# Two column attentions: first operands, near biases and constants moved into the projection phase ahead

## The diff under test

The tiles for qT, kT, v and the biases are now allocated around both blocks. The projection block stores the parts of the first quad's 32 rows ahead of the other 96, loads that quad's operands, loads the near biases of the first two quads, and fills the constants; the values go straight to the tile the products read. The bias vector is computed before q and k, its subtraction goes from VectorE to GpSimd, its two table loads go to ScalarE's queue. The four copies that spread the first quad's far bias go from GpSimd in the attention block to VectorE at the end of the projection block. The operands of the other three quads are still loaded in the attention block.

```diff
+BIASES = 2
+UNIT_ORDER = (1, 0, 3, 2)
...
+def tile_of(g, hh):
+    return 2 * g + hh // 2
+def load_near(sp, bias, bias_rows, g, hh, ready):
+    row = bias_rows[Q4 * g + hh, :]
+    sp.dma_start(bias[g % BIASES * Q4 + hh][:, FAR - 1:FAR + NEAR], bass.AP(row.tensor, row.offset + FAR - 1, [[1, P], [1, NEAR + 1]])).then_inc(ready, 16)
+def load_operand(eng, dst, dram, g, hh, D, ready):
+    h, base = Q4 * g + hh, HALF * (hh % 2)
+    eng.dma_start(dst[tile_of(g, hh)][base:base + NP3 * D, :], dram[:, h * D:(h + 1) * D, :]).then_inc(ready, 16)
+def spread_far(eng, bias, b):
+    return eng.tensor_copy(bias[b][:, 0:FAR - 1], bias[b][:, FAR - 1:FAR].broadcast_to([P, FAR - 1]))
...
+        def store_first(eng, n, dram, order):
+            eng.wait_ge(parts_ready[n], 3)
+            for j, p in enumerate(order):
+                eng.dma_start(dram[j, 0:FIRST, :], part[n][p][0:FIRST, :]).then_inc(first_stored[n], 16)
+        def load_first(eng, n, dst, dram):
+            eng.wait_ge(first_stored[n], 16 * NP3)
+            if n == 1:
+                eng.wait_ge(minus_ones, 2)
+            for hh in UNIT_ORDER:
+                load_operand(eng, dst, dram, 0, hh, D, first_loaded)
+        def store_others(eng, n, dram, order):
+            for j, p in enumerate(order):
+                eng.dma_start(dram[j, FIRST:E, :], part[n][p][FIRST:E, :]).then_inc(others_stored, 16)
         @block.sync
...
             if buckets is not None:
-                sp.dma_start(rb[:], rel_bias).then_inc(table_loaded, 16)
-                sp.dma_start(oh[:], onehot).then_inc(table_loaded, 16)
-            n_stored = 2 * NP3
-            sp.wait_ge(parts_ready[0], 3)
-            for j, p in enumerate(Q_PARTS):
-                sp.dma_start(q_parts[j], part[0][p][:]).then_inc(stored, 16)
+                sp.wait_ge(above_ready, 1)
+                sp.dma_start(vec_dram, above[:]).then_inc(vec_stored, 16)
+            store_first(sp, 0, q_parts, Q_PARTS)
             if buckets is not None:
-                sp.wait_ge(above_ready, 1)
-                sp.dma_start(vec_dram, above[:]).then_inc(stored, 16)
-                n_stored += 1
-            sp.wait_ge(stored, 16 * n_stored)
+                sp.wait_ge(vec_stored, 16)
+                for hh in UNIT_ORDER:
+                    load_near(sp, T.bias, vec_dram, 0, hh, near_loaded)
+            load_first(sp, 0, T.qT, q_parts)
+            store_others(sp, 0, q_parts, Q_PARTS)
+            if buckets is not None:
+                for hh in UNIT_ORDER:
+                    load_near(sp, T.bias, vec_dram, 1, hh, near_loaded)
+                sp.wait_ge(near_loaded, 16 * 2 * Q4)
+            sp.wait_ge(first_loaded, 16 * 2 * Q4)
+            sp.wait_ge(others_stored, 16 * 2 * NP3)
...
         def _(pe):
+            if buckets is not None:
+                pe.wait_ge(table_loaded, 32)
+                for g, bank in enumerate((2, 3, 6, 7)):
+                    pe.matmul(ps[0:heads, bank, :], rb[:], oh[:, g * BANK:(g + 1) * BANK], start=True, stop=True).then_inc(vec_done, 1)
             pe.wait_ge(loaded, 16 * n_loads)
...
                     pe.matmul(ps[:, 4 * n + g, :], w[:, n, :], S.xT[:, 1 + g * BANK:1 + (g + 1) * BANK], start=True, stop=True).then_inc(qk_done, 1)
-            if buckets is not None:
-                pe.wait_ge(table_loaded, 32)
-                for g, bank in enumerate((2, 3, 6, 7)):
-                    pe.matmul(ps[0:heads, bank, :], rb[:], oh[:, g * BANK:(g + 1) * BANK], start=True, stop=True).then_inc(vec_done, 1)
             for g in range(BANKS):
...
         def _(act):
+            if buckets is not None:
+                act.dma_start(rb[:], rel_bias).then_inc(table_loaded, 16)
+                act.dma_start(oh[:], onehot).then_inc(table_loaded, 16)
+                for g, bank in enumerate((2, 3, 6, 7)):
+                    act.wait_ge(vec_done, g + 1)
+                    act.activation(vec[:, g * BANK:(g + 1) * BANK], ps[0:heads, bank, :], ACT.Copy, scale=-1.0).then_inc(vec_ready, 1)
             act.wait_ge(nb_ready, 1)
...
                                    bias=nbq[:, n:n + 1], scale=scale if n == 0 else 1.0).then_inc(full_ready[n], 1)
-            if buckets is not None:
-                for g, bank in enumerate((2, 3, 6, 7)):
-                    act.wait_ge(vec_done, g + 1)
-                    act.activation(vec[:, g * BANK:(g + 1) * BANK], ps[0:heads, bank, :], ACT.Copy, scale=-1.0).then_inc(vec_ready, 1)
+            act.wait_ge(v_ones, 1)
             for g in range(BANKS):
                 act.wait_ge(v_done, g + 1)
-                act.activation(v_sb[:, 4 * g:4 * g + 4, :], ps[:, g, :].rearrange("p (t d) -> p t d", t=4), ACT.Copy)
-            act.wait_ge(parts_ready[1], 3)
-            for j, p in enumerate(K_PARTS):
-                act.dma_start(k_parts[j], part[1][p][:]).then_inc(stored, 16)
+                act.activation(T.v[:, 4 * g:4 * g + 4, :, 0:D], ps[:, g, :].rearrange("p (t h d) -> p t h d", t=4, d=D), ACT.Copy)
+            store_first(act, 1, k_parts, K_PARTS)
+            load_first(act, 1, T.kT, k_parts)
+            store_others(act, 1, k_parts, K_PARTS)
...
         @block.vector
...
             dve.drain().then_inc(nb_ready, 1)
+            for b in range(2):
+                dve.memset(T.kT[b][:], -1.0).then_inc(minus_ones, 1)
+            if buckets is not None:
+                for b in range(Q4):
+                    dve.memset(T.bias[b][:, FAR + NEAR:BIAS_COLS], 0.0)
             split(dve, 0)
             if buckets is not None:
-                dve.wait_ge(vec_ready, 4)
-                dve.tensor_scalar(above[:], vec[:], vec[:, 2 * L - 1:2 * L], None, ALU.subtract).then_inc(above_ready, 1)
+                for i, hh in enumerate(UNIT_ORDER):
+                    dve.wait_ge(near_loaded, 16 * 2 * Q4)
+                    spread_far(dve, T.bias, hh)
         @block.gpsimd
         def _(pool):
+            pool.memset(T.v[:], 1.0).then_inc(v_ones, 1)
+            for b in range(2, 4):
+                pool.memset(T.kT[b][:], -1.0)
+            if buckets is not None:
+                pool.wait_ge(vec_ready, 4)
+                pool.tensor_scalar(above[:], vec[:], vec[:, 2 * L - 1:2 * L], None, ALU.subtract).then_inc(above_ready, 1)
+                pool.drain()
             split(pool, 1)
...
-        def load_operands(eng, g):
-            for hh in UNIT_ORDER:
-                h, b = Q4 * g + hh, tile_of(g, hh)
-                if hh % 2:
-                    eng.wait_ge(minus_ones if b < 2 else other_minus_ones, b + 1 if b < 2 else b - 1)
-                for dst, dram in ((qT[b], operands[0]), (kT[b], operands[1])):
-                    eng.dma_start(dst[HALF * (hh % 2):HALF * (hh % 2) + AUG, :], dram[:, h * D:(h + 1) * D, :]).then_inc(qk_ready[b], 16)
...
                     sp.dma_start(qT[tile_of(g, hh)][base:base + 2, hf * BANK:(hf + 1) * BANK], least[2 * hh:2 * hh + 2, H % 2, :]).then_inc(rows_in, 16)
-            if bias_rows is not None:
-                load_bias(0)
             for g in range(1, QUADS):
-                load_operands(sp, g)
-                if bias_rows is not None and g < BIASES:
-                    load_bias(g)
+                load_operands(g)
             w, w_dram = w_out
             sp.dma_start(w, w_dram).then_inc(w_loaded, 16)
...
-            for b in range(2, 4):
-                pool.memset(kT[b][:], -1.0).then_inc(other_minus_ones, 1)
-            pool.memset(v[:], 1.0)
-            pool.drain()
-            pool.tensor_copy(v[:, :, :, 0:D], v_sb[:].rearrange("p t (h d) -> p t h d", d=D)).then_inc(v_ready, 1)
+            for b in range(4, heads // 2):
+                pool.memset(kT[b][:], -1.0).then_inc(minus_ones, 1)
             if bias_rows is not None:
+                parts(0)
                 for hh in range(Q4):
...
                 pool.drain()
-                zones(0)
-            for b in range(4, heads // 2):
```

More of the change, by code:

```diff
@@ L268, with head_projection_phase @@
 NP3 = len(Q_PARTS)
-def head_projection_phase(nc, S, name, wq, wk, wv, biases, v_sb, q_parts, k_parts, heads, buckets=None):
-    scale = -1.0 / float(np.sqrt(E // heads))
+Q4 = 4
+FAR = 6 * P
+NP_NEAR = 3
+NEAR = 2 * P
+HALF = 64
+BIASES = 2
[10 more added lines that the diff above has]
+    return eng.tensor_copy(bias[b][:, 0:FAR - 1], bias[b][:, FAR - 1:FAR].broadcast_to([P, FAR - 1]))
+def head_projection_phase(nc, S, name, wq, wk, wv, biases, T, q_parts, k_parts, heads, buckets=None):
+    D = E // heads
+    scale = -1.0 / float(np.sqrt(D))
     BANKS = L // BANK
+    FIRST = Q4 * D
     with ExitStack() as ctx:
@@ L286, in head_projection_phase @@
         loaded, qk_done, full_ready = sem("loaded"), sem("qk_done"), [sem("q_ready"), sem("k_ready")]
-        parts_ready, v_done, stored = [sem("q_parts"), sem("k_parts")], sem("v_done"), sem("stored")
-        nb_ready = sem("nb_ready")
+        parts_ready, v_done = [sem("q_parts"), sem("k_parts")], sem("v_done")
```

(55 more changed lines are left out.)

## The program it belongs to

```python
def _L0_attn_ref(x, wq, bq, wk, bk, wv, bv, wo, bo, rel_bias):
    ...
    scores = jnp.einsum('bhqd,bhkd->bhqk', q, k) / np.sqrt(HEAD_DIM)
    ...
    bucket_ids = relative_position_bucket(relative)
    bias = rel_bias[bucket_ids]
    bias = jnp.transpose(bias, (2, 0, 1))
    attn = jax.nn.softmax(scores + bias[None], axis=-1)
    out = jnp.einsum('bhqk,bhkd->bhqd', attn, v)
    out = out.transpose(0, 2, 1, 3).reshape(Bx, Lx, C)
    return jnp.einsum('blc,dc->bld', out, wo) + bo

def _L1_attn_ref(x, Wq, Wk, Wv, Wo):
    ...
    scores = jnp.einsum('bhqd,bhkd->bhqk', q, k) / jnp.sqrt(jnp.float32(HS))
    causal = jnp.tril(jnp.ones((SL, SL), dtype=bool))
    scores = jnp.where(causal, scores, jnp.float32(-jnp.inf))
    attn = jax.nn.softmax(scores, axis=-1)
    out = jnp.einsum('bhqk,bhkd->bhqd', attn, v)
    ...
```

## Where the time went without the edit

| what | value |
|---|---|
| device time, median of 3 | 3307.47 us (3214.82 to 3371.4) |
| time of the profiled execution | 3197.21 us |
| its span (slowest core) | 3195.3 us (cores from 3176.8) |
| TensorE busy | 2530.2 us (79%) |
| VectorE busy | 1955.9 us (61%) |
| ScalarE busy | 1756.1 us (55%) |
| GpSimd busy | 870.5 us (27%) |
| mean granted TensorE clock of that core | 0.855 |
| row scores of layer 0's attention (L1642) | 89.4 us busy, 39.9 us idle before them, 32.4 us of it until a DMA of kT |

### Its profile

How to read it: one execution, slowest core, us unless ns; L and a number is a source line. 1 busy time by engine, 2 the same in 40 slices (tenths; PEclk the granted TensorE clock), 3 DMA queues, 4 the chain that set the end, 5 groups by cost and what they waited for, 6 DMA issues and landing times. The chain is left out here.

```text
span 3195.3 us, 45526 instructions; the slowest of 8 cores (3176.8 to 3195.3 us)
## 1 busy us (share of the span) xinstructions
PE 2530.2 (79%) x13768; PEld 1646.8 (52%) x13768; DVE 1955.9 (61%) x5451; ACT 1756.1 (55%) x4270; POOL 870.5 (27%) x847
## 2 busy tenths in 40 slices
PE   4898588865994333899999999978548898989896
PEld 1223366651223222366666666656327777777775
DVE  3884577744633997377777777622335666666664
ACT  1686376732551223377777777622226777777773
POOL 4110554411000688000000000000036455555550
PEclk6899799975765566599999999989659999999997
DMA  5110100002000122111101101010020000000000
GB/s 97 19 8 1 65 1 1 1 3 80 2 1 17 53 79 79 42 29 29 28 15 29 29 22 28 1 53 4 14 79 2 27 28 15 21 15 28 8 1 4
DMA packets 73755, 84.87 MB, mean 27 GB/s; under 512 B 8525, under 2 KB 59642, under 8 KB 72314
## 3 DMA queue, kind: packets, MB, share of 16 engines
q1 hardware_dynamic: 70666, 76.71, 9.6%
q10 hardware_dynamic: 2592, 4.72, 0.4%
q0 software_dynamic: 256, 0.52, 0.1%
HBM read 56.71 MB, written 25.10 MB: 26 GB/s over the span
## 5 line engine op out<-in xcount | busy, mean ns | idle before, releaser
L580 PE MATMUL l2a_att_ps<-l2a_att_kT,l2a_att_qT 68*128 68x512 f32 (+3 forms) x1536 | 578.8, 517 | 17.3 <-DMA l2a_att_kT<-l2a_k_node 17.3
L580 PEld LDWEIGHTS l2a_att_ps<-l2a_att_kT,l2a_att_qT 68*128 68x128 f32 x1536 | 274.8, 199 | 231.5 <-issue 201.4
L654 ACT ACTIVATE l2a_att_other<-l2a_att_ps 128x512 f32<-128x512 f32 (+3 forms) x384 | 184.4, 489 | 242.5 <-PE l2a_att_ps L580 242.5
L715 DVE TENSOR_TENSOR l2a_att_s<-l2a_att_ps,l2a_att_other 128x512 f32<-128x512 f32 (+3 forms) x384 | 208.5, 555 | 154.4 <-ACT l2a_att_other L654 150.7
L720 DVE CUSTOM_DVE_ANT_0 l2a_att_s<-l2a_att_s,mask 128x128 f32<-128x128 f32 (+7 forms) x256 | 194.2, 759 | 34.1 <-issue 0.5
L550 POOL COPY l2a_att_weight<-l2a_weight 128x16 f32<-128x16 f32 x16 | 10.6, 664 | 690.3 <-PE l2a_att_ps L611 690.1
L643 ACT ACTIVATE l2a_att_s<-l2a_att_s,l2a_att_least 128x128 f32<-128x128 f32 (+7 forms) x256 | 197.4, 771 | 0.0
L1287 DVE CUSTOM_DVE_ANT_0 l3f_layers_s<-l3f_layers_ps,l3f_layers_mask 128x160 f32<-128x160 f32 x384 | 109.0, 321 | 142.8 <-PE l3f_layers_ps L1129 136.4
L1797 DVE CUSTOM_DVE_ANT_0 l0a_att_dump<-l0a_att_ps,l0a_att_bias 128x1024 f32<-128x1024 f32 x128 | 153.3, 1218 | 29.0 <-PE l0a_att_ps L1642 24.2
L1249 ACT ACTIVATE l3f_layers_s<-l3f_layers_s,l3f_layers_low 128x160 f32<-128x160 f32 x384 | 160.1, 418 | 15.1 <-DVE l3f_layers_low L1287 13.6
L1150 PE MATMUL l3f_layers_ps<-l3f_layers_v,l3f_layers_pT 128*128 128x64 f32 x768 | 141.6, 266 | 31.8 <-ACT l3f_layers_pT L1263 30.5
(11 more groups left out here) (569 smaller groups left out, 6428.3 us busy)
## 6 DMA issues: line engine op xcount, KB each, us to landing
l3f_layers_wqkv<-in_L_ffn_Wqkv SPq DMA_DIRECT2D x6, 1536.0 KB
l2a_q<-l2a_route_q_stage SPq DMA_DIRECT2D x8, 1024.0 KB
l2a_k<-l2a_route_k_stage SPq DMA_DIRECT2D x8, 1024.0 KB, 5.3
l2a_att_qT<-l2a_q SPq DMA_DIRECT2D x16, 512.0 KB
l2a_att_kT<-l2a_k SPq DMA_DIRECT2D x16, 512.0 KB
l2f_w<-in_L_ffn_W SPq DMA_DIRECT2D x2, 2048.0 KB
l3f_layers_wo<-in_L_ffn_Wo SPq DMA_DIRECT2D x6, 512.0 KB, 3.6
l0a_att_bias<-l0a_vec SPq DMA_DIRECT2D x16, 128.5 KB
```

Source lines behind the costliest of these rows:

```text
L580: mm = pe.matmul(banks[:, c, 0:w], qT[b][0:K, at:at + P], kT[b][0:K, c * L + k0:c * L + k0 + w], start=True, stop=True)
L654: act.activation(other[:, use % 2, 0:w], unit_banks(use)[:, 1, 0:w], ACT.Copy).then_inc(other_ready, 1)
L715: dve.tensor_tensor(x[:, k0:k0 + w], banks[:, 0, 0:w], other[:, use % 2, 0:w], ALU.min).then_inc(unit_read, 1)
```

## Timing with the edit

Run time stayed within half a per cent, up by 0.4%.

The changed kernel takes 3217.74 us where the kernel before takes 3205.93 us (medians of 14 executions each). In some executions of either kernel the cores of one die get a lower clock and the time is up to 6% longer, so the ratio is taken without them, the first three times before had a median of 3307.47 us, and the profiled execution of the changed kernel (cores 4 to 7 at a granted clock of 0.81 against 0.86) is read on core 0. The ratio is 1.004, with a 95% interval of 1.0023 to 1.0057: about 13 us slower, outside what the measurement leaves open. Stages are compared by the median over the eight cores.

The account below looks back on a forecast made before the run. The prediction took DMA latency and a block boundary as the bound where the change acts. About 6 us off layer 1 and 2 off layer 0 gave 8 us off 3307, hence 3300 us, range 3195 to 3335.

Parts of the forecast that it names:

- 24 us for eight near loads: Layer 0, projection block: eight near bias loads of 128.5 KB at 42 GB/s take about 24 us.
- from about 28 us: Layer 0: the time from which the prediction adds near loads, stores and copies up to 63 us.
- 8 for stores and operands not overlapped: Layer 0, projection block: 8 us added to the near loads' 24 for stores and operand loads that do not overlap.
- the block's end at 63 us and scores from 65: Layer 0: sum to 63 us, then 2 us of block start and constants; scores at 65 against 67.
- 3 us for the copies of the far bias: Layer 0, projection block's end: four copies of 0.82 us after the last near load, taken as 3 us.
- 6 us gained: Layer 1: row scores without a stop from about 745 us instead of 751.43, removing some 6 us.
- the block's end 13 us behind the first k store: Layer 1: projection block's end estimated at about 743 us; k stores were issued from 730.03 us before the change.
- Its terms (4, 3 and 2 us): Layer 1: storing 32 rows first about 4 us, four k loads of 96 KB 3 us, a landing 2 us.
- about 4 us: Layer 1, projection block: storing the first quad's 32 rows first takes about 4 us.
- a rate of about 150 GB/s at a DMA share of 0.40: Attention before the change: all quads' loads share this rate, so the first quad's 768 KB wait behind later quads.
- The way to the other side: Layer 0's projection held past 80 us by second-quad bias loads and later q, k; layer 1 late; 3320 us; no separate chance.
- a margin of 2 us in layer 0: Layer 0: scores without a stop at 65 us against 67, about 2 us removed.

## Looking back

### Why the prediction was wrong

It forecast 3300 us from 3307, 8 us or a quarter of a per cent faster. Measured was 0.4% slower, 3217.74 us against 3205.93. Its direction was wrong. Its range of 3195 to 3335 us held the time, but it was as wide as the spread of the three times before and says nothing for the reasoning.

**The main cause.** In layer 0 the change puts the near bias loads of two quads within the projection block (they load, for each head, 128 rows of the stored bias vector; a quad is four heads). The rows start 4 bytes apart in DRAM, and such a load is slow: 362 ns for a packet of 1028 bytes, 23 us of all 16 DMA engines for eight loads. Before, the second quad's loads were issued at 55.33 us in the attention block, and the row scores ran at 60.69 us and without a stop from 66.99 us without waiting for them. Now all eight stand in front of the scores, and they hold the stores and loads of k that the block must finish. With the second quad's four loads alone moved back behind the block, the ratio to the kernel before went from 1.004 to 0.9988 and layer 0's attention was done 12.9 us earlier, of 16.7 lost. With the rows of all eight loads 512 bytes apart, in the same places of the same queue, it was done 21.1 us earlier.

**Layer 0: the cost of the near loads was right, the sum around it was not.** The prediction had 24 us for eight near loads; the packets come to 23.2 us. The step that failed is what it put around them: start "from about 28 us", "8 for stores and operands not overlapped", hence the block's end at 63 us and scores from 65. The block ended at 81.0 us on core 0 and the scores ran from there, 18 us later than that sum: 9.5 by its start and 8.5 by its terms. Its 3 us for the copies of the far bias did no harm; they took 1.96 us and k's path ended after them.

- *The start.* The first near load was issued at 37.48 us, 9.5 us later than assumed. The bias vector now goes ahead of q and k: its eight table matmul pieces took 7.00 us, and its subtraction 5.45 us on GpSimd, where the kernel before had 2.05 on VectorE. With that order put back alone, the near loads were issued at 33.5 us, for the vector has to be computed, stored and read back in either order. Layer 0's attention was done only 3.4 us earlier and the kernel stayed at a ratio of 1.0039. So the order is a second, small part; the rest of the 9.5 us is in either order, and 28 us was too early for both (at 28.24 us the kernel before only issued the vector's store).
- *The 8 us.* From 37.5 to 81.0 it is 43.5 us; the prediction's terms add to 35. With 23.2 us of near packets, 20.3 us are left where it had 8 and 3. It added traffic as if every transfer could fill what the near loads left. But k is a chain of three links in one queue: store the first rows, load them when they have landed, store the rest. On core 0 the first stores took 21.25 us from issue until the loads could start, the loads 9.67 us to issue, the rest 6.14 us and about 6 to land. With the near rows 512 bytes apart the first link took 5.5 to 7.6 us on the eight cores, against 17.8 to 22.8. With the second quad's near loads out of the block it took 10.5 to 12.0 us from the first k load to the block's end, against 21.2 to 25.4. When those near loads were issued but not waited for, the block did not start earlier (81.5 us against 79.9), so it is not the wait on the biases that the block's end paid for, but their traffic on k's path. The Trainium skill, "DMA: Bandwidth & Descriptors", section "Queues, rings and completion order", says that a DMA engine takes turns between the queues it has work for, a packet of several descriptors at a time. The trace does not show the turns, but agrees that the queues share the engines: beside SyncE's near loads, the first k stores of ScalarE's queue took 15.3 us to land, and 2.8 us when the near rows were apart.

**Layer 1: right mechanism, wrong size.** The prediction had 6 us gained, with the block's end 13 us behind the first k store. Its terms (4, 3 and 2 us) add to 9, and it does not say what the other 4 are. Measured by the 16th unit of row scores, counted from the projection's first matmul, the gain is 2.3 us in the changed kernel and 2.8 us with layer 1 alone changed, whose ratio was 0.9997 (0.9982 to 1.0012). The mis-sized term is the "about 4 us" for the first k stores: from 737.97 to 745.64 us it took 7.7. The first q stores of the same size, with nothing beside them, took 4.0 (732.61 to 736.60 us). Beside those of k the rest of the q stores was issued, at 739.67, into the same engines (share 0.92, 292 GB/s from 740 to 745 us); that this is the reason was not tested alone. The rest of k, which the prediction let overlap, was issued behind the k loads and landed only by 756 us. All that the scores need is there at the block's start, but the start itself moved: 18.0 us behind the first k store instead of 6.3, and these 11.7 us ate most of the wait that the change removed.

That later quads' loads share a rate of about 150 GB/s at a DMA share of 0.40 was read rightly. By the Trainium skill, "DMA: Bandwidth & Descriptors", section "Why a DMA increments its semaphore by 16 and not by 1", a transfer is split over the largest count up to 16 that divides the slowest dimension of both sides; here these are 48 partitions and 6 parts, so 6 engines, a share of 0.375. The trace agrees, with 0.37 at 125 GB/s where only such loads ran (in the kernel with the near rows 512 bytes apart).

**The way to the other side.** The prediction named the very course that came: the second quad's near loads and the later q and k hold layer 0's projection past 80 us, and layer 1's block ends late as well. It gave it 3320 us, 0.4% up. Of its two reasons the near loads are the main one (12.9 us) and the later q and k the small one (3.4 us). It was treated as the exception, though its own sum held 24 us of slow loads ahead of the scores and left a margin of 2 us in layer 0.

**The size of the whole.** The three times before, with their spread of 157 us, hid an effect of this size; 14 executions a side told 0.4% apart.

### What to carry to other kernels

Moving a transfer earlier helps only if it does not stand in front of what the next stage waits for: ahead of a block's end, load what the first instructions behind it need, and leave for later what they don't. Weigh a transfer by the time that its packets hold the engines, not by its bytes: here 1 MB of near biases cost 23 us and 3 MB of stores some 8 (1536 packets of 2048 bytes at 88 ns in the kernel before, over 16 engines). When a chain of store, load and store shares the DMA engines with slow traffic, every link pays; add the links, not the bytes.

### What the runs showed of the hardware

- Reading 128 rows of 1028 bytes that start 4 bytes apart in DRAM ran at 362 ns a packet, 512 bytes apart at 55 ns (core 0), with the same count, bytes and queue. The rows 512 bytes apart start 3068 bytes into the vector's row and multiples of 512 behind it, so none starts at a multiple of 64 bytes, and they are fast: an odd start alone is not the reason. They also still overlap, each by half of its 1028 bytes with the next, so sharing bytes alone is not the reason either. Whether it is how close the starts are, or how few bytes of DRAM all 128 rows cover (1.5 KB against 66 KB), was not taken apart.
- A full set of DMA engines is seen in the issuing queue: six stores that issue in 2.7 us took 9.3 and 12.4 us, four loads that issue in 3.5 us took 9.7 and 14.5 us. Which group it falls on differs by core within one execution: in the changed kernel the four k loads took 3.4 to 13.6 us.
- A subtraction over 16 partitions x 2048 fp32 took 5.45 us on GpSimd, and 1.27 to 3.14 us on VectorE, mostly 2.05 or 3.13. Table matmuls of 32 x 512 fp32, eight pieces, took 7.00 us as the first work behind 6.55 us of idle TensorE, and 3.60 us behind q and k; the granted clock was 1.00 from 15 to 25 us, where they took 7.00, and 1.00 from 19 to 23 us, where they took 3.60, so as recorded it does not explain the difference, and what does was left open. It is not of the table alone: in the kernel before the pieces of q and k, the first work behind 6.23 us of idle TensorE, came 0.86 us apart until about 17.7 us and 0.43 behind that.
